# Seven block products in place of eight in a SwiGLU stage, with a changed start

## The chip, the cores and the metric

The kernel runs on one core of one Trainium2 chip. The metric is device time in microseconds (us) of one execution. Engines are named as the profile names them: PE is TensorE (matrix products), PEld its weight loads, DVE is VectorE, ACT is ScalarE, POOL is GpSimd, SP is SyncE, which here only issues DMAs.

## The reference, cut to what matters

Input `x` is 32 sequences of 128 tokens with 512 features; `cond` holds one vector of 128 numbers for each sequence. Four layers follow each other. The last one ends in the feed-forward part that the change rewrites.

```python
x = _L0_cond_ref(...)   # layer norm, * weight + bias, + tanh(cond @ lin_w.T + lin_b)
x = _L1_cond_ref(...)   # x*scale*rsqrt -> 512->2x2048 GELU-gated product, int8-like rounding,
                        # ternary down_w (2048->512): wq = clip(round(w*s), -1, 1)/s, s = 1/mean|w|
x = _L2_cond_ref(...)   # adapter 512->128->512 whose weights depend on the sequence
# _L3: attention with 16 heads of 32 inside each sequence, then
def _swiglu(x, gate_w, hidden_w, out_w, out_b):
    return silu(x @ gate_w.T) * (x @ hidden_w.T) @ out_w.T + out_b    # 512 -> 2048 -> 512
return x + f_alpha * _swiglu(_ada_rmsnorm(x, t, ffn_gamma_w, ffn_beta_w), ...)
```

## The kernel before, in words

A tile is one sequence: 128 tokens by 512 features. Matrix products of full precision are made of three products of rounded numbers: a value is split in `hi` (rounded) and `lo` (the rest), and `product3` issues hi*hi, hi*lo and lo*hi into the same PSUM bank.

Three phases follow each other on all engines, each with its instructions written out for every engine in its own block; order on an engine is the order of the text, and engines meet only in semaphores.

- `phase_a` (layers 0 and 1): one tile per round. On PE a round is `up(t, 0..3)` (24 matmuls of 512 columns each) and `down(t-1)` (16 matmuls with the ternary weights `down_q`). It starts with loads of the conditions, of the up weights in four parts `j` (`up_raw`, 2 MB each) and of the down weights. ACT makes `up_hi[j]`, DVE `up_lo[j]`. DVE also sums |w| of the down weights in four parts (`magnitude`), takes the mean and rounds the weights to -1, 0, 1 (`ternary`, three instructions for a part). The first tile needs a row of shifts that is computed, stored to DRAM (`row_dram`) and loaded back broadcast to all partitions.
- `phase_b` (layer 2 and attention): one tile `t` per round, with the softmax of tile t-1 and the output of tile t-2 beside it. Rounds 4 to 27 are a loop. The last rounds, from `LAST_ROUNDS` = 31 on (31, 32, 33), are issued from `phase_c` with pieces of its own preparation put between (`fill`).
- `phase_c` (the SwiGLU): eight groups of four tiles (512 tokens), 16 feature blocks `j` of 128 in a group. For each block PE makes gate and hidden, each 4 chunks of 128 features times `product3` = 12 matmuls of 512 columns, and then the `down` product of the block before (12 matmuls into four output banks). ACT makes SiLU, `d_hi`, `s_hi`; DVE the product and `s_lo`; POOL `d_lo`. The split weights of all 16 blocks stay in SBUF. The four tiles of the next group are normalized, transposed on PE and split during a group. After the last block of a group DVE takes the four output banks, adds `out_b`, multiplies by alpha and adds the residual.

## Time and profile before

| | us |
|---|---|
| median of 3 runs (lowest, highest) | 2771.17 (2768.12, 2771.66) |
| the profiled execution: its own time | 2773.2 |
| its span in the trace | 2771.4 |
| PE busy | 2678.0 (97%) |
| DVE, ACT, POOL busy | 1228.4, 1026.5, 709.0 |
| chain that ended last: PE | 92% |
| mean granted TensorE clock | 0.982 |

The page of the profile in 40 slices of 69 us, in tenths of busy time (PEclk in tenths of the full clock):

```profile
PE   4899999999999969999999998999999999999998
DVE  3743343443434457777777773322222222222222
ACT  3122222222221156666666664423232323333321
POOL 1111121111212134444444442212112111212112
PEclk7999999999999989999999998999999999999999
DMA  6456666566663231121121123221212212121221
```

Read it from left to right: two slices of start, phase A until slice 14, phase B until slice 24, phase C from slice 25. PE is the engine with a 9 nearly everywhere. The other engines' loads show where they could stand in its way: DVE and ACT at 7 and 6 in phase B, at 2 and 3 in phase C.

### The profile page before, as it was taken

What the parts mean: (1) busy time and instruction counts of PE and PEld (TensorE: products, weight loads), DVE (VectorE), ACT (ScalarE), POOL (GpSimd) and SP (SyncE); (2) the same over time, 40 slices, a digit from 0 to 9 for tenths busy, and PEclk for the clock granted to TensorE, in tenths of its full rate; (3) what the DMA queues carried; (4) which work ended last, traced back from release to release, by engine and by line L of the source; (5) the groups of instructions that cost most, each with busy time, mean ns of one, the idle gap of its engine ahead of it and who ended that gap; (6) DMA issues with size and microseconds to landing.
All of it is one profiled execution on the core that took longest, in us unless ns stands there. A gap on an engine that the chain in (4) does not pass through costs nothing.

```text
span 2771.4 us, 36698 instructions
## 1 busy us (share of the span) xinstructions
PE 2678.0 (97%) x13296; PEld 2065.8 (75%) x13296; DVE 1228.4 (44%) x2035; ACT 1026.5 (37%) x1915; POOL 709.0 (26%) x698
## 2 busy tenths in 40 slices
PE   4899999999999969999999998999999999999998
PEld 3676767767677747777777776888888888888887
DVE  3743343443434457777777773322222222222222
ACT  3122222222221156666666664423232323333321
POOL 1111121111212134444444442212112111212112
PEclk7999999999999989999999998999999999999999
DMA  6456666566663231121121123221212212121221
GB/s 252 111 139 162 171 154 171 138 164 172 154 170 82 54 129 58 58 71 62 57 72 61 57 71 124 69 65 50 80 55 67 66 57 76 46 80 47 88 68 46
DMA packets 293236, 268.33 MB, mean 97 GB/s; under 512 B 210353, under 2 KB 210353, under 8 KB 291185
## 3 DMA queue, kind: packets, MB, share of 16 engines
q1 hardware_dynamic: 292704, 265.82, 33.4%
q8 instruction: 87, 1.43, 0.2%
q10 hardware_dynamic: 400, 0.72, 0.1%
q14 instruction: 45, 0.36, 0.0%
HBM read 207.57 MB, written 42.14 MB: 90 GB/s over the span
## 4 chain that ended last, share of the span: by engine, by line
PE 92%; DVE 2%; DMA 2%; ACT 1%; issue 1%; POOL 1%; SPq 0%; DVEq 0%; ACTq 0%; POOLq 0%
PE bank L135 26%; PE bank L137 25%; PE bank L136 25%; PE bank L1104 4%; PE bank L691 4%; PE bank L679 2%; PE bank L1142 1%; PE bank L1163 1%; PE bank L1179 1%; DMA c_d_raw<-in_out_t 1%; PE bank L1601 1%; DMA a_hq_t<-a_h_q 1%; PE bank L669 0%; DMA a_early_feature_w<-in_feature_w 0%; DVE a_up_lo L516 0%
## 5 line engine op out<-in xcount | busy, mean ns | idle before, releaser
L135 PE MATMUL bank<-a_up_hi,a_h_hi 128*128 128x512 f32 x1024 | 416.7, 407 | 8.9 <-DVE a_h_lo L541 3.7
L135 PE MATMUL bank<-c_u_hi,c_w_hi 128*128 128x512 f32 x1024 | 403.8, 394 | 0.0
L137 PE MATMUL bank<-c_u_hi,c_w_lo 128*128 128x512 f32 x1024 | 401.2, 392 | 0.0
L137 PE MATMUL bank<-a_up_hi,a_h_lo 128*128 128x512 f32 x1024 | 401.2, 392 | 0.0
L136 PE MATMUL bank<-c_u_lo,c_w_hi 128*128 128x512 f32 x1024 | 401.1, 392 | 0.0
L136 PE MATMUL bank<-a_up_lo,a_h_hi 128*128 128x512 f32 x1024 | 400.4, 391 | 0.0
L1502 DVE TENSOR_TENSOR c_prod<-bank,c_prod 128x512 f32<-128x512 f32 x128 | 88.6, 692 | 642.3 <-PE bank L137 642.3
L1384 POOL TENSOR_TENSOR c_d_lo<-c_d_raw,c_d_hi 128x512 fp32r<-128x512 f32 x128 | 164.8, 1288 | 780.3 <-ACT c_d_hi L1428 780.3
L523 DVE TENSOR_TENSOR a_hidden<-bank,a_hidden 128x512 f32<-128x512 f32 x128 | 88.5, 691 | 472.1 <-PE bank L137 472.1
L135 PEld LDWEIGHTS bank<-a_up_hi,a_h_hi 128*128 128x128 f32 x1024 | 193.5, 189 | 103.7 <-issue 53.7
L395 ACT ACTIVATE a_hidden<-bank 128x512 f32<-128x512 f32 x128 | 76.5, 598 | 438.1 <-PE bank L137 426.9
L1425 ACT ACTIVATE c_prod<-bank 128x512 f32<-128x512 f32 x128 | 76.6, 598 | 431.9 <-PE bank L137 430.9
L137 PEld LDWEIGHTS bank<-a_up_hi,a_h_lo 128*128 128x128 f32 x1024 | 193.2, 189 | 42.4
L137 PEld LDWEIGHTS bank<-c_u_hi,c_w_lo 128*128 128x128 f32 x1024 | 192.0, 187 | 43.8
L136 PEld LDWEIGHTS bank<-c_u_lo,c_w_hi 128*128 128x128 f32 x1024 | 192.2, 188 | 42.2
L135 PEld LDWEIGHTS bank<-c_u_hi,c_w_hi 128*128 128x128 f32 x1024 | 192.2, 188 | 42.1
L136 PEld LDWEIGHTS bank<-a_up_lo,a_h_hi 128*128 128x128 f32 x1024 | 193.7, 189 | 37.7
L136 PE MATMUL bank<-c_d_lo,c_s_hi 128*128 128x512 f32 x512 | 199.9, 390 | 0.0
L135 PE MATMUL bank<-c_d_hi,c_s_hi 128*128 128x512 f32 x512 | 199.6, 390 | 0.0
L137 PE MATMUL bank<-c_d_hi,c_s_lo 128*128 128x512 f32 x512 | 199.3, 389 | 0.0
L868 POOL TENSOR_TENSOR b_prob<-b_prob,b_inv 128x512 f32<-128x512 f32 x128 | 133.4, 1042 | 229.6 <-DVE b_inv L1042 228.6
L1433 ACT ACTIVATE c_s_hi<-c_prod 128x512 fp32r<-128x512 f32 x128 | 80.6, 630 | 240.4 <-DVE c_prod L1502 240.4
(188 smaller groups left out, 4586.9 us busy)
## 6 DMA issues: line engine op xcount, KB each, us to landing
a_ring<-in_gen_t SPq DMA_DIRECT2D x128, 512.0 KB, 4.6
c_d_raw<-in_out_t SPq DMA_DIRECT2D x128, 256.0 KB, 2.9
gen_dram<-a_stage SPq DMA_DIRECT2D x128, 128.0 KB, 5.0
a_x<-in_x SPq DMA_DIRECT2D x32, 256.0 KB, 4.4
a_raw_up_raw<-in_up_t SPq DMA_DIRECT2D x4, 2048.0 KB, 19.8
x_dram<-a_x SPq DMA_DIRECT2D x32, 256.0 KB, 3.0
b_first_adapter<-gen_dram SPq DMA_DIRECT2D x16, 512.0 KB, 3.8
b_adapter<-gen_dram SPq DMA_DIRECT2D x16, 512.0 KB, 3.9
```

The lines of the kernel that those rows point to most:

```text
L135: nc.tensor.matmul(out, a[0], b[0], start=first, stop=False)
L136: nc.tensor.matmul(out, a[0], b[1], start=False, stop=False)
L137: return nc.tensor.matmul(out, a[1], b[0], start=False, stop=last)
L395: nc.scalar.activation(hidden[:, j * 512:(j + 1) * 512], gate_bank[j % 2][:, :], ACT.Gelu)\
L523: nc.vector.tensor_tensor(part, val_bank[j % 2][:, :], part, ALU.mult).then_inc(s["hid"], 1)
L691: done = nc.tensor.matmul(y_bank[:, :], hq_t[:, f, :], g.down_q[:, f, :], start=(f == 0), stop=(f == Q - 1))
L868: nc.gpsimd.tensor_tensor(prob[c % 2][:, :, :], prob[c % 2][:, :, :], inv[c % 2][:, :].unsqueeze(2).to_broadcast([P, HC, P]), ALU.mult)\
L1104: last = nc.tensor.transpose(dst[:, c * P:(c + 1) * P], src[:, c * P:(c + 1) * P], g.ident[:, :])
L1384: nc.gpsimd.tensor_tensor(d_lo[j % 2][:, :], d_raw[j % 2][:, :], d_hi[j % 2][:, :].bitcast(F32), ALU.subtract).then_inc(s["d_lo"], 1)
L1425: nc.scalar.activation(prod[:, :], b_gate[:, :], ACT.Silu).then_inc(s["silu"], 1)
L1433: nc.scalar.activation(s_hi[j % 2][:, :], prod[:, :], ACT.Copy).then_inc(s["s_hi"], 1)
L1502: nc.vector.tensor_tensor(prod[:, :], b_hid[:, :], prod[:, :], ALU.mult).then_inc(s["prod"], 1)
```

## The change

**The last stage.** Eight tiles now make a set: two halves of 512 tokens. For a feature block of 128, gate and hidden of both halves are a 2x2 block product: the weights A11, A12 (gate, first and second 256 features of the input) and A21, A22 (hidden), the inputs B11, B21 (first half) and B12, B22 (second half). Instead of eight block products the kernel makes seven (the Strassen-Winograd form), with S1 to S4 as sums of weight blocks and T1 to T4 as sums of input blocks. A `unit` is one feature block of one set: 7 terms of 6 matmuls of 512 columns. Intermediate sums are read from PSUM: ACT copies bank `b_x` three times in a unit (`p1s`, `u2s`, `u3s`) while it goes on accumulating, DVE adds them to other banks, PE waits for each copy (`cp`) ahead of the next term. POOL makes the second half's product (`second`). In a set 16 units come first, each with the down block of the unit before, for the first half; then 17 down blocks in a row: the last of the first half and the 16 of the second half (its hidden values lie in `s2`). There are 4 sets, 64 units.

**Weights.** The split weights now are seven blocks of 256 columns (1792 columns, hi and lo) for each unit and are held for two units only. In set 0 they are made: load (512 KB), POOL's four sums (`combine_w`), ACT's `weights_hi`, DVE's `weights_lo`, then stored to DRAM (`keep_w`); in sets 1 to 3 they are loaded back (`load_w`, 4 DMAs, 1.8 MB a unit).

**The end of phase B.** `LAST_ROUNDS` is 29: rounds 29 to 33 are issued from phase C. Eight squares are in rounds 29 and 30, eight normalizations, transposes and adaptions in round 31 (`extra`), the seven `hi` and the eleven DVE instructions for the inputs in round 32.

**Second tiles.** The residual sums of the second half are made by POOL inside the units and stored back (`load_ahead`, `ahead`, `store_ahead`).

**The start.** `up_raw` parts 1 to 3 are issued once the first shift has landed; ACT makes `up_hi[1]` ahead of the first tile's square and takes over `magnitude`; DVE makes the row of shifts ahead of the conditions, and the mean and the rounding of the down weights later in round 1; PE's matmul for the mean stands behind `up(1, 1)`. An unused bf16 identity is gone.

```diff
-LAST_ROUNDS = NT - 1
+LAST_ROUNDS = NT - 3
...
-        for j in range(2):
-            sp.dma_start(up_raw[:, j, :, :, :], a["up_t"][j, :, :, :, :]).then_inc(g.landed[j], 16)
-        load_x(Tile(0, 1))
-        for j in range(2, J):
+        for j in range(J):
+            if j == 1:
+                load_x(Tile(0, 1))
+                sp.wait_ge(s_shift[0], 16)
             sp.dma_start(up_raw[:, j, :, :, :], a["up_t"][j, :, :, :, :]).then_inc(g.landed[j], 16)
...
+        def magnitude(k):
+            part = slice(k * Q // C, (k + 1) * Q // C)
+            act.wait_ge(g.parts[k], 16)
+            nc.scalar.activation(g.down_q[:, part, :].rearrange("p q d -> p (q d)"),
+                                 down_raw[k % 2][:, :, :].rearrange("p q d -> p (q d)"), ACT.Abs,
+                                 accum_out=w_sum[:, k:k + 1]).then_inc(s_wsum, 1)
...
-                magnitude(0)
-                magnitude(1)
...
-            if t.i == 1:
-                ternary(0)
             multiply(t, 0)
             if t.i == 0:
                 weights_lo(3)
+            multiply(t, 1)
             if t.i == 1:
+                mean()
+                dve.wait_ge(s_wq, 4)
+                dequantize(p)
+                ternary(0)
                 ternary(1)
-            multiply(t, 1)
-            if t.i == 0:
-                magnitude(2)
+            multiply(t, 2)
+            if n.exists:
+                h_lower(n)
             if t.i == 1:
                 ternary(2)
-            multiply(t, 2)
-            if n.exists:
-                h_lower(n)
-            if t.i == 0:
-                magnitude(3)
-            if t.i == 1:
                 ternary(3)
             fill()
             multiply(t, 3)
 
         first_tile = Tile(0, 0)
+        token_stats(first_tile)
         rows_first()
-        conditions()
-        token_stats(first_tile)
         wait(dve, s["stats"], first_tile, 1, 1)
         nc.vector.bn_aggr(stats[0][:, 6:8], stats[0][:, 0:6]).then_inc(s["meanvar"], 1)
         rows_last()
         layer_norm(first_tile)
+        conditions()
         weights_lo(0)
+        h_lower(first_tile)
         weights_lo(1)
-        h_lower(first_tile)
         run(body)
...
+            up(t, 1)
+            generate(t, 1)
...
+    A11, A12, A22, S1, S2, S3, S4, A21 = range(8)
+    B11, B21, B22, T1, T2, T3, T4 = range(7)
+    order = (B11, T1, B21, T2, T3, T4, B22)
+    combos_in_order = (("t", 0), ("lo", B11), ("lo", T1), ("t", 1), ("lo", B21), ("lo", T2), ("t", 2), ("t", 3),
+                       ("lo", T3), ("lo", T4), ("lo", B22))
+    slots = [k % 2 if k % (2 * Q) < Q else (k - Q) % (2 * Q) % 3 for k in range(2 * Q * SETS)]
...
+        def load_raw(j):
+            sp.wait_ge(s["w_lo"], j)
+            w = a["ffn_w"][j, :, :, :, :]
+            sp.dma_start(wf[:, 0:2, :].rearrange("p m f -> p (m f)"),
+                         w[:, 0, :, :].rearrange("p c f -> p (c f)")).then_inc(s_raw, 16)
+            for c, m in ((0, A21), (2, A22)):
+                sp.dma_start(wf[:, m, :], w[:, 1, c:c + 2, :].rearrange("p c f -> p (c f)")).then_inc(s_raw, 16)
+
+        def keep_w(j):
+            for n, x in enumerate((w_hi, w_lo)):
+                sp.dma_start(g.w_dram[j, n, :, :], x[j % 2][:, :, :].rearrange("p m f -> p (m f)").bitcast(F32))\
+                    .then_inc(s_kept[j % 2], 16)
+
+        def load_w(u, parts=range(4)):
+            if 0 in parts:
+                sp.wait_ge(s["y"], used_by(u))
+            for i in parts:
+                x, m, end = (w_hi, w_lo)[i // 2], (0, 4)[i % 2], (4, 7)[i % 2]
+                sp.dma_start(x[u % 2][:, m:end, :].rearrange("p m f -> p (m f)").bitcast(F32),
+                             g.w_dram[u % Q, i // 2, :, m * KH:end * KH]).then_inc(s_w[u % 2], 16)
+
...
+        def combine_w(j):
+            pool.wait_ge(s_raw, 48 * (j + 1))
+            for n, (to, x, y, op) in enumerate(((S1, A21, A22, ALU.add), (S2, S1, A11, ALU.subtract),
+                                                (S3, A11, A21, ALU.subtract), (S4, A12, S2, ALU.subtract))):
+                if n in (1, 3):
+                    pool.wait_ge(s["sw"], 4 * j + n)
+                nc.gpsimd.tensor_tensor(wf[:, to, :], wf[:, x, :], wf[:, y, :], op).then_inc(s["sw"], 1)
...
+        def second(u):
+            pool.wait_ge(s["silu2"], u + 1)
+            nc.gpsimd.tensor_tensor(s2[u % Q][:, :], s2[u % Q][:, :], g2[:, :], ALU.mult).then_inc(s["s2"], 1)
...
+        def copy(u, n, to):
+            act.wait_ge(s["xz"], 5 * u + (1, 3, 4)[n])
+            act.wait_ge(s[("c11", "c12", "c22")[n]], u)
+            nc.scalar.activation(to[:, :], b_x[:, :], ACT.Copy).then_inc(s["cp"], 1)
...
+                u, k = Q * e + j, 2 * Q * e + j
+                if j:
+                    hidden_hi(k - 1)
+                if j == 0:
+                    down_hi(k)
+                copy(u, 0, p1s)
+                if more and 1 <= j <= 8:
+                    square(8 * (e + 1) + j - 1, junk[:, :])
+                if j:
+                    silu(u - 1, g2, "c12", "silu2")
+                if e == 0 and j + 1 < Q:
+                    weights_hi(j + 1)
+                copy(u, 1, u2s)
+                silu(u, g1, "c11", "silu1")
+                if more and 2 <= j <= 9:
+                    adapt(8 * (e + 1) + j - 2)
+                copy(u, 2, u3s)
+                if more and 1 <= j <= 8:
+                    normalize(8 * (e + 1) + j - 1)
+                if more and j == Q - 1:
+                    upper(e + 1, 0)
+                    upper(e + 1, 1)
+                down_hi(k + 1)
...
+        def first_combos(i):
+            for n in ((0, 1, 2), (3, 4, 5, 6), (7, 8, 9, 10), ())[i]:
+                combos(0, n)
...
+        for t in rounds[:2]:
+            last.vector(t)
+        last.vector(rounds[2], extra=normalize)
+        dve.wait_ge(last.s["v_ps"], NT)
+        dve.wait_ge(last.s["adp"], NT)
+        last.vector(rounds[3], first_combos)
+        dve.wait_ge(last.s["score"], (NT - 1) * C)
+        last.vector(rounds[4])
+        weights_lo(0)
+        dve.wait_ge(last.s["x3"], NT)
...
+                add_gate1(u)
+                if e == 0 and j + 1 < Q:
+                    weights_lo(j + 1)
+                if e and 1 <= j < 5:
+                    finish(2 * e - 1, j - 1)
+                add_hidden2(u)
+                if more and j == Q - 1:
+                    combos(e + 1, 0)
+                    combos(e + 1, 1)
+                multiply(u)
+                add_gate2(u)
...
+        def term(u, m, n, to, first):
+            if u % Q == 0:
+                pe.wait_ge(s["u_lo"], 7 * (u // Q) + order.index(n) + 1)
+            for c in range(2):
+                part = slice(c * P, (c + 1) * P)
+                pairs = ((w_hi, u_hi), (w_hi, u_lo), (w_lo, u_hi))
+                for i, (w, x) in enumerate(pairs):
+                    done = nc.tensor.matmul(to[:, :], w[u % 2][:, m, part], x[n][:, c, :], start=first and c + i == 0,
+                                            stop=c == 1 and i == 2, skip_group_check=not first)
+            return done
+
+        def down(k):
+            pe.wait_ge(s["s_lo"], k + 1)
+            pe.wait_ge(s["d_lo"], k + 1)
+            for q in range(4):
+                if k % Q == 0 and k:
+                    pe.wait_ge(s["ya"], 4 * (k // Q - 1) + q + 1)
+                done = product3(nc, b_out[q][:, :], [x[slot(k)][:, q * P:(q + 1) * P] for x in (s_hi, s_lo)],
+                                [x[slot(k)][:, :] for x in (d_hi, d_lo)], k % Q == 0, k % Q == Q - 1)
             done.then_inc(s["out"], 1)
...
+                u, k = Q * e + j, 2 * Q * e + j
+                if e == 0:
+                    pe.wait_ge(s["w_lo"], j + 1)
+                else:
+                    pe.wait_ge(s_w[u % 2], w_left + 64 * ((u - Q) // 2 + 1))
+                if u:
+                    pe.wait_ge(s["prod"], u)
+                term(u, A11, B11, b_x, True).then_inc(s["xz"], 1)
+                if u:
+                    pe.wait_ge(s["c11"], u)
+                term(u, A12, B21, b_z, True).then_inc(s["xz"], 1)
+                if e + 1 < SETS and 2 <= j <= 9:
+                    transpose(8 * (e + 1) + j - 2)
+                pe.wait_ge(s["cp"], 3 * u + 1)
+                term(u, S2, T2, b_x, False).then_inc(s["xz"], 1)
+                if u:
+                    pe.wait_ge(s["c12"], u)
+                term(u, S1, T1, b_y, True).then_inc(s["y"], 1)
+                pe.wait_ge(s["cp"], 3 * u + 2)
+                term(u, S3, T3, b_x, False).then_inc(s["xz"], 1)
+                if j:
+                    down(k - 1)
+                pe.wait_ge(s["cp"], 3 * u + 3)
+                term(u, A22, T4, b_x, False).then_inc(s["xz"], 1)
+                pe.wait_ge(s["c22"], u + 1)
+                term(u, S4, B22, b_y, False).then_inc(s["y"], 1)
+            for j in range(Q - 1, 2 * Q):
+                down(2 * Q * e + j)

```

What the change does to ACT's order in a block of the last stage. Before, one block of a group in the part that repeats (c_prod is SiLU or product, bank a PSUM bank):

```order
L1425 ACTIVATE c_prod<-bank 128x512
L1428 ACTIVATE c_d_hi_12321<-c_d_raw_12319 128x512
L1433 ACTIVATE c_s_hi_12315<-c_prod 128x512
L89 REGISTER_ALU
L1448 ACTIVATE c_ada<-c_x_in,c_stats_12348 128x512
```

After, one unit of set 0, its tenth (L1600 are the three copies of b_x, L1604 the two SiLUs, L1595 the seven weight blocks of the next unit):

```order
L1621 ACTIVATE c_s_hi_11720<-c_g_11710 128x512
L1600 ACTIVATE c_p1s<-bank 128x512
L1604 ACTIVATE c_g_11711<-c_g_11711 128x512
L1595 ACTIVATE c_w_hi_11728<-c_wf 128x1792
L1600 ACTIVATE c_u2s<-bank 128x512
L1604 ACTIVATE c_g_11710<-c_g_11710 128x512
L1575 ACTIVATE c_uf_11751<-bank,keep_cond_f 128x128 x2
L1575 ACTIVATE c_uf_11753<-bank,keep_cond_f 128x128 x2
L1600 ACTIVATE c_u3s<-bank 128x512
L1611 ACTIVATE c_d_hi_11703<-c_d_raw_11717 128x512
```

Three copies that PE waits for are new, and the copy `u2s` stands behind the 1792 columns of `w_hi`.

DVE's order in round 1 of phase A. Before (L507, L509, L511 are a part of `ternary`, L523 and L525 a `multiply`, L541 the residual of the split input of tile 2):

```order
L535 TENSOR_SCALAR a_x_70<-a_x_70,a_stats_78 128x512
L507 TENSOR_SCALAR a_early_down_raw_86<-a_early_down_raw_86,keep_small 128x2048
L509 TENSOR_SCALAR a_early_down_raw_86<-a_early_down_raw_86 128x2048
L511 TENSOR_SCALAR keep_down_q<-a_early_down_raw_86 128x2048
L523 TENSOR_TENSOR a_hidden<-bank,a_hidden 128x512
L525 TENSOR_REDUCE a_part_max<-a_hidden 128x1
L507 TENSOR_SCALAR a_early_down_raw_87<-a_early_down_raw_87,keep_small 128x2048
```

After, the same place and what follows it:

```order
L544 TENSOR_SCALAR a_x_70<-a_x_70,a_stats_78 128x512
L532 TENSOR_TENSOR a_hidden<-bank,a_hidden 128x512
L534 TENSOR_REDUCE a_part_max<-a_hidden 128x1
L532 TENSOR_TENSOR a_hidden<-bank,a_hidden 128x512
L534 TENSOR_REDUCE a_part_max<-a_hidden 128x1
L502 TENSOR_REDUCE a_quant_83<-bank 128x1
L504 TENSOR_SCALAR keep_small<-a_quant_83 128x1
L507 RECIPROCAL keep_small<-keep_small 128x1
L508 TENSOR_SCALAR keep_small<-keep_small 128x1
L564 TENSOR_TENSOR a_quant_80<-a_quant_80,keep_small 128x1
L516 TENSOR_SCALAR a_early_down_raw_86<-a_early_down_raw_86,keep_small 128x2048
```

The two first multiplies of round 1 moved ahead of the mean (L502) and of the first part of the rounding (L516), and the mean moved behind the quantization of tile 0.

## Rows read from the trace of the kernel before

**Rows 1.** Busy time of each engine by stretch (us), granted clock, DMA share, GB/s.

```profile
0.00:50.94 50.94, 14.10 (x51) 9.94 (x51) 14.74 (x17) 15.22 (x14) 7.02 (x18) 0.64 0.74 291
50.94:111.56 60.62, 50.14 (x202) 40.33 (x203) 51.93 (x59) 15.18 (x25) 10.04 (x12) 0.89 0.37 113
...
1640.00:1689.40 49.40, 36.89 (x221) 26.43 (x220) 29.21 (x50) 27.44 (x56) 14.03 (x18) 0.83 0.18 64
1689.40:2762.20 1072.80, 1071.51 (x4721) 874.23 (x4719) 279.99 (x384) 331.33 (x623) 219.65 (x193) 1.00 0.22 69
```

**Rows 2.** Groups of PE instructions in the last stage: two of seven.

```profile
L135 PE MATMUL bank<-c_u_hi,c_w_hi 128*128 128x512 f32 x1024 | 403.8, 394 | 0.0
...
L1601 PE MATMUL bank<-keep_ident,c_ada 128*128 128x128 f32 x112 | 17.4, 278 | 1.3 <-ACT c_ada L1448 1.2
```

**Rows 3.** PE in order of time: start, duration, name; around a transpose, and its end.

```profile
2005.16 0.39 PE L137 MATMUL bank<-c_d_hi,c_s_lo 128*128 128x512 f32 x1
...
2005.97 0.48 PE L135 MATMUL bank<-c_u_hi,c_w_hi 128*128 128x512 f32 x1
...
2761.84 0.39 PE L137 MATMUL bank<-c_d_hi,c_s_lo 128*128 128x512 f32 x1
```

**Rows 4.** Groups of ACT, DVE and POOL instructions in the last stage: busy, mean ns.

```profile
L1425 ACT ACTIVATE c_prod<-bank 128x512 f32<-128x512 f32 x128 | 76.6, 598 | 431.9 <-PE bank L137 430.9 <-DVE c_s_lo L1504 1.0
...
L1455 ACT ACTIVATE c_ada<-bank,keep_cond_f 128x128 f32<-128x128 f32 x112 | 41.8, 452 | 0.0
...
L1415 ACT ACTIVATE c_w_hi<-c_raw_w_raw 128x1024 fp32r<-128x1024 f32 x14 | 14.7, 1052 | 1.0 <-DMA c_raw_w_raw<-in_ffn_w 1.0
...
L1502 DVE TENSOR_TENSOR c_prod<-bank,c_prod 128x512 f32<-128x512 f32 x128 | 88.6, 692 | 642.3 <-PE bank L137 642.3
...
L1494 DVE TENSOR_TENSOR c_w_lo<-c_raw_w_raw,c_w_hi 128x1024 fp32r<-128x1024 f32 x15 | 18.3, 1218 | 0.0
...
L1384 POOL TENSOR_TENSOR c_d_lo<-c_d_raw,c_d_hi 128x512 fp32r<-128x512 f32 x128 | 164.8, 1288 | 780.3 <-ACT c_d_hi L1428 780.3
```

**Rows 5.** DMA issues in the last stage: size, us to landing; and a busy stretch.

```profile
c_raw_w_raw<-in_ffn_w SPq DMA_DIRECT2D x14, 512.0 KB, 4.8
...
1700.00:1710.00 10.00, 10.00 (x44) 8.05 (x43) 4.16 (x5) 5.26 (x9) 3.35 (x4) 1.00 0.85 314
```

**Rows 6.** The chain that ended last, in the first 50 us.

```profile
25.72 8.37 DMA row_dram<-a_early_row_out
34.11 5.62 DMA a_shift<-row_dram
...
41.88 3.52 ACT a_up_hi L387
45.42 4.43 DVE a_up_lo L516
```

**Rows 7.** The start and round 1 in order of time, PE and ACT.

```profile
50.94 0.80 PE L135 MATMUL bank<-a_up_hi,a_h_hi 128*128 128x512 f32 x1 [3.71 <-DVE a_h_lo L541]
...
95.98 0.72 ACT L430 ACTIVATE a_x_n<-a_x,a_stats 128x512 f32<-128x512 f32 x1 [0.55 <-POOL a_stats L380]
...
111.56 5.87 PE L691 MATMUL bank<-keep_down_q,a_hq_t 128*128 128x512 bf16 x16 [5.25 <-DVE keep_down_q L511]
```

**Rows 8.** The last attention rounds: DVE's row that ends rounds 29, 30, 31 and 33.

```profile
1615.22 0.69 DVE L1091 TENSOR_TENSOR b_y_alpha<-bank,b_alpha 128x512 f32<-128x512 f32 x1 [0.23 <-PE bank L137]
...
1636.02 0.69 DVE L1091 TENSOR_TENSOR b_y_alpha<-bank,b_alpha 128x512 f32<-128x512 f32 x1 [0.23 <-PE bank L137]
...
1658.70 0.68 DVE L1091 TENSOR_TENSOR b_y_alpha<-bank,b_alpha 128x512 f32<-128x512 f32 x1
...
1689.64 0.69 DVE L1091 TENSOR_TENSOR b_y_alpha<-bank,b_alpha 128x512 f32<-128x512 f32 x1 [5.58 <-PE bank L137]
```

**Rows 9.** DVE and POOL beside each other as the last stage starts.

```profile
1690.25 1.22 DVE L1494 TENSOR_TENSOR c_w_lo<-c_raw_w_raw,c_w_hi 128x1024 fp32r<-128x1024 f32 x1
...
1690.41 2.22 POOL L893 TENSOR_TENSOR b_x<-b_x,b_y_alpha 128x512 f32<-128x512 f32 x1 [10.25 <-DVE b_y_alpha L1091]
```

850 lines of the change are left out of this document (478 added, 372 removed).

## The prediction, made before the changed kernel ran

> **What bounds the kernel now.** I read the page first, then busy time by stretch, then the waits of PE at the seams. The page has PE busy 97% of the span and on 92% of the chain. By stretch [rows 1] the last stage runs from 1689.40 to 2762.20, 1072.8 us of which PE is busy 1071.5 at clock 1.00: nothing else bounds it, so what counts there is the number of matmuls. The stretches in which PE is not full are the start (14.1 of 50.9 us, then 50.1 of 60.6) and the last attention rounds (36.9 of 49.4 us, clock 0.83). All parts of the change touch one of these three.
>
> **Price of a matmul.** The last stage holds 4608 matmuls of 512 columns: 3072 for gate and hidden (three groups of 1024 as in [rows 2]) and 1536 for down. It holds 28 tile transposes (x112 in four each). One transpose takes 2005.97 - 2005.16 = 0.81 us from start to start in place of 0.23, so 0.58 us [rows 3]; 28 make 16.2. The rest, (1072.8 - 16.2) / 4608, is 0.2293 us a matmul. Six (a term) take 1.38 us, twelve (a down block) 2.75, and a unit of 42 + 12 takes 12.4.
>
> **Part 1, seven products for eight.** 64 units x 42 = 2688 in place of 3072 matmuls; down stays at 1536. 4224 x 0.2293 = 968.5, and 24 transposes (eight move into the attention rounds) 13.9: 982.4 in place of 1072.8, so **-90**. The matmuls keep their shape, and no engine but PE is near its limit. ACT has in a unit three copies and two SiLUs at 0.60, two splits at 0.63, and beside them at most 3.1 of preparation: about 7.4 of 12.4 us. DVE has five instructions at 0.69 to 0.79, POOL two at 1.3 [rows 4].
>
> **Part 2, waits within a unit.** I laid the unit out with these durations and 0.2 us from a matmul's last issue to its reader. Copy 1 may start at 1.6 and ends at 2.2; PE wants it at 2.75. Copy 2 may start at 4.3, PE wants it at 5.5. Copy 3 may start at 7.1 and PE wants it behind the down block, at 9.6. The product that frees b_x ends 0.4 before PE needs the bank. So a unit in sets 1 to 3 waits for nothing. What is exposed is at the joints of a set. Behind unit 15 the down block has no other work ahead of it: product, s_hi and s_lo follow each other after the bank is full, 1.7 us. Between the first and second half's down blocks PE waits for DVE to empty an output bank, 1.0. In unit 0 no down block covers copy 3, 0.9. With some 0.4 for the crowded DVE behind the four scalings this is 4 us a set: **+16**. If the covers hold less well than I drew, each 0.1 us in a unit is 6.4 in all.
>
> **Part 3, set 0's weights.** Seven blocks are 1792 columns: on ACT 1.75 x 1.05 = 1.8 us, on DVE 1.75 x 1.22 = 2.1 us; a 256-column sum on POOL is about half of 1.29, four in a chain about 3 us; the load of 512 KB took 4.8 [rows 4, 5]. That is a loop of 11.7 us through one buffer against a unit of 12.4 to 13: it fits, but hardly. On ACT the 1.8 us stand ahead of copy 2. With SiLU and square ahead they end at 5.4, so copy 2 at 6.0, wanted at 5.5 (6.1 where a transpose stands between). I take **+4** for 15 units; with the loop late by 1 us it would be +15. At the start of the set nothing is ahead: weights of unit 1 are only loaded behind the last attention output, about 1693, and are split at 1703 while PE stands in unit 0 ahead of copy 2; **+6** for units 0 to 2.
>
> **Part 4, streamed weights.** In sets 1 to 3 a unit loads 2 x 128 x 1792 x 4 bytes = 1.84 MB, and with down weights, inputs and residuals 2.6 MB: 210 GB/s over 12.4 us. The trace shows 314 GB/s at share 0.85 with the same kind of load [rows 5] and 69 GB/s at 0.22 as the stage's mean [rows 1], which is 314 to 370 at full share. A unit's weights are asked for a whole unit ahead and take about 6 us at that rate. Cost nothing; the cover is some 4 us, and if it is gone the excess counts 48 times.
>
> **Part 5, the attention rounds at the end.** Round 30 takes 1636.02 - 1615.22 = 20.8 us, round 31 22.7, rounds 32 and 33 together 30.9 [rows 8]. Into rounds 29 and 30 come four squares each, by the 0.60 of a copy and some more for reading out the sum about 3 us on ACT ahead of copies that PE wants; round 31, which had four squares, is 1.9 longer than round 30 although it has no next tile. I take +1.5 each. Round 31 gets eight transposes, eight adaptions (28 took 41.8 us of ACT [rows 4], so 12) and loads that are issued only when a transpose has freed a buffer, two of them behind PE's value product: +5. Round 32 gets eleven DVE instructions of 1.2 us, each (1024 columns, as c_w_lo), where it carried four of half the size before, in a chain that DVE is part of twice: +6. Then PE waits for the first weights' residual, 2.1 us behind the row at 1689.64, where before it went on at once: +3. In all **+17**, between +8 (all in gaps: PE idles 12.5 us there) and +28.
>
> **Part 6, the start.** Now the shifts are stored at 25.72 behind the features' product and take 8.4 and 5.6 us amid 8 MB of weights; then ACT splits part 1 (3.5) and DVE (4.4) ahead of h_lo [rows 6]. In the change the row is ready at about 13, its return at about 23, as the bulk is held back until then. The bulk then counts: part 1 lands at about 30 (2 MB at 400 GB/s and 2 us), ACT splits it until 34, and square, norm, transpose, h_hi, h_lo bring PE's first matmul to about 40.6 in place of 50.94 [rows 7], -10. In round 1 part of this goes back: PE's matmul for the mean now waits for all four magnitudes on ACT, of which two (2048 columns each, so about half of the 3.5 us of 4096 and the reading of the sum, 2) come only behind x_n of tile 2, which was at 95.98, some 16 us into the round. That puts the mean 7 us later into it than before, and the rounding of the weights with it. I reckon the first `down` at 35 us into round 1 in place of 32: +3. Together **-7**, between -12 and +2.
>
> **Sum.** -90 + 16 + 4 + 6 + 17 - 7 = -54. Against the profiled execution's 2773.2 that is 2719. The median of the runs is 2.0 below that execution: **2717**. The edits not named (identity, residuals of the second tiles: POOL and SP have room) cost nothing.
>
> **Rivals.**
> 1. *The port between DVE and POOL.* POOL's sum took 2.22 us where DVE's w_lo ran beside it, about 1.3 being the price of such an instruction [rows 4, 9]; for some 0.9 us it stood still. POOL now has second, d_lo, and in set 0 combine_w, all with DVE instructions that read two SBUF tiles beside them. If POOL's chain in set 0 slips by 1 us, the 15 units are late by about as much behind w_hi, and each middle of a set by the wait for d_lo: +15 to +20, 2735. Against it: in sets 1 to 3 POOL is busy 3 of 12 us. The Trainium skill, SBUF — State Buffer, section on the shared port pair, says that a DVE instruction with two SBUF inputs and a POOL instruction that reads SBUF exclude each other entirely for their whole length. The trace agrees at this one place.
> 2. *Joints and covers cost nothing.* If the seams hide as before (PE waits of 1.2 us in all of the old stage), and rounds 29 to 32 take it in their gaps: -90 + 6 + 8 - 10 = -86 against the joint's least cost of +8: 2694.
> 3. *The streamed weights bind, slower than before.* Place: sets 1 to 3, PE waits for the load at a unit's start. It decides from 13.5 us a unit, that is below 192 GB/s for 2.6 MB: then the 48 units give back 54 us. At 170 GB/s a unit is 15.3, +139: 2856. For it: stretches of phase A moved 113 GB/s at share 0.37 [rows 1], which is 305 at full share, already lower than 370; here reads and broadcasts mix. Against it: 305 is far above 192.
> 4. *It does not do what it says*: more waits than counted in every unit, 0.5 us or more in 64, eat 32 us: 2749. For it: PE waits six times within a unit where it waited twice in a block.
>
> **Chances.** Forecast 0.57 (own range 2705 to 2730), rival 1 0.15, rival 2 0.10, rival 4 0.12, rival 3 0.04, both rival 3 in small and 4 together, so near no change, 0.02. The range goes from 2693 to 2750. This kernel's measurement tells 0.2%, 5.5 us, from nothing: faster 0.94, same 0.02, slower 0.04.
>
> **What would show it.** Right: the last stage at 1008 us by stretch, PE full in it outside four gaps of 1 to 2 us a set; PE's first 512-column matmul of phase A at 40 to 42; the last stage begins at about 1689 - 7 + 14. Wrong: PE waits for `c_w` DMAs in sets 1 to 3 (rival 3); POOL instructions in the stage with means well above 1.3 and PE waits for ACT's copy 2 in set 0 (rival 1); waits named at copies or at the product in every unit (rival 4). If the whole-unit covers fail, the sum's second term is wrong; if round 1 of phase A stalls for the mean by more than 10 us, its last.

## The result, and the profile after

The changed kernel takes 2749.95 us, the median of 4 runs (2748.18 to 2754.33); before took 2770.5 beside it. The ratio is 0.9925, with a 95% interval of 0.9911 to 0.9938: faster by 20.6 us where 54 were forecast. The direction was right, the size was not: the time lies above the forecast's own range of 2705 to 2730.

The profiled execution took 2748.22 us, its span 2746.4, mean granted clock 0.982. The page of it, as the one shown of before (40 slices of 69 us):

```profile
PE   5899999999999969999999995999999999999998
DVE  4643444434434457777777775454632453263225
ACT  4222222222221156666666673654454445343333
POOL 2121111111212134444444443675334232432333
PEclk7999999999999999999999998999999999999999
DMA  6456666566663141112112122765565547554643
```

The last stage now carries DMA at 3 to 7 tenths where it had 1 to 2, the other engines at 2 to 7 where they had 1 to 3, and PE is still at 9: no other engine has become the bound. One slice, the 25th, where attention meets the last stage, has fallen to 5.

The stretches around it (start:end, length, busy time of PE, its loads, DVE, ACT, POOL, clock, DMA share, GB/s) answer to [rows 1]:

```profile
1700.00:1740.00 40.00, 30.29 (x105) 22.53 (x105) 12.69 (x12) 13.60 (x20) 15.78 (x16) 0.85 0.72 262
1740.00:2700.00 960.00, 940.27 (x4067) 753.36 (x4066) 409.56 (x466) 416.63 (x740) 404.66 (x371) 1.00 0.57 195
```

The seams, PE in order of time (start, duration, what, idle time before it and who ended it), answer to [rows 7, 8]:

```profile
39.03 0.79 PE L136 MATMUL bank<-a_up_hi,a_h_hi 128*128 128x512 f32 x1 [2.39 <-DVE a_h_lo L550]
...
978.90 5.00 PE L697 MATMUL bank<-keep_down_q,a_hq_t 128*128 128x512 bf16 x16 [12.28 <-DMA a_hq_t<-a_h_q]
...
1694.42 1.11 PE L1129 MATMUL bank<-keep_ident,b_prob 128*128 128x128 f32 x4 [9.05 <-POOL b_prob L877]
...
1705.91 0.77 PE L1844 MATMUL bank<-c_u_hi,c_w_hi 128*128 128x512 f32 x1 [2.91 <-DVE c_w_lo L1722]
1706.48 0.63 PE L1844 MATMUL bank<-c_u_lo,c_w_hi 128*128 128x512 f32 x1
1706.90 0.63 PE L1844 MATMUL bank<-c_u_hi,c_w_lo 128*128 128x512 f32 x1
...
1711.91 0.50 PE L1844 MATMUL bank<-c_u_hi,c_w_hi 128*128 128x512 f32 x1 [1.67 <-ACT c_p1s L1600]
1718.25 0.50 PE L1844 MATMUL bank<-c_u_hi,c_w_hi 128*128 128x512 f32 x1 [3.28 <-ACT c_u2s L1600]
```

The last stage begins at 1705.91 and PE's last product ends at 2737.3: 1031.4 us, where before took 1072.8 [rows 1] and the forecast was 1008. What lies behind it, 9.1 us, is as before. So 23 us of the miss are in the last stage, and 6 between 978.90 (the last `down` of phase A, 7.0 us sooner than before, as forecast) and 1705.91.

PE's waits in the stage, from 1735 on (in total, times, longest), are these:

```profile
PE bank L136 <- DVE c_s_lo L1728: 10.8, 10, 1.4
PE bank L136 <- DVE c_al L1761: 3.5, 4, 0.9
PE bank L136 <- DVE c_third_s_lo L1728: 2.6, 3, 0.9
PE bank L1844 <- ACT c_u3s L1600: 2.1, 3, 0.7
PE bank L1844 <- ACT c_u2s L1600: 0.5, 1, 0.5
```

They are 19.5 us, and but for the last row they stand at the joints of the four sets (with their units 0) and in the `down` stretches. The forecast had 20 here, but shared out otherwise: 16 for the joints, which took 19.0, and 4 for the units of set 0, which took 0.5. With the 6.8 us of units 0 to 2 (1.67, 3.28, 0.69, 1.16) the idle times are 26.3 us against 26 forecast. So the missing 23 us are not in the idle times at all. They are seen only when one counts from start to start of PE's matmuls. In time order, at three places, two of before (odd group, even group) and one of after:

Before, an odd group:

```profile
1900.03 0.39 PE L135 MATMUL bank<-c_u_hi,c_w_hi 128*128 128x512 f32 x1
...
1901.85 0.39 PE L137 MATMUL bank<-c_u_hi,c_w_lo 128*128 128x512 f32 x1
```

Before, an even group:

```profile
2059.90 0.39 PE L135 MATMUL bank<-c_u_hi,c_w_hi 128*128 128x512 f32 x1
...
2062.00 0.40 PE L135 MATMUL bank<-c_u_hi,c_w_hi 128*128 128x512 f32 x1
```

After:

```profile
1899.63 0.39 PE L1844 MATMUL bank<-c_u_lo,c_w_hi 128*128 128x512 f32 x1
...
1901.97 0.39 PE L1844 MATMUL bank<-c_u_hi,c_w_lo 128*128 128x512 f32 x1
```

These are 8 steps of 0.2275 us, 9 of 0.2333, 10 of 0.234. Counted over the whole stage (steps under 0.30 us), after has 4084 with a mean of 0.2322; before has 0.2269 in groups 1, 3, 5, 7 and 0.2317 in groups 0, 2, 4, 6, the mean of which, 0.2293, was the price of a matmul in the forecast. I had seen the mean only.

One thing more is hidden in the idle times. PE's 0.39 us for a matmul overlap the next one, so a wait of 1.67 us shows between two starts that lie 2.06 apart, where a stream has 0.23: it costs 1.83. The 27 steps over 0.5 us cost 31.2 us in this way, against 26.3 of idle time.

### The profile page after: what moved, and what is told of

The parts are those of the page before. It is cut to its first block, busy times and chain, and to the rows that moved or that the text cites. A ratio compares the mean times of both kernels' runs of the same rounds, so it can differ in the third digit from the quotient of the medians.

```text
span 2746.4 us, 36490 instructions
## 1 busy us (share of the span) xinstructions
PE 2613.1 (95%) x12881; PEld 1993.6 (73%) x12912; DVE 1389.8 (51%) x2147; ACT 1156.1 (42%) x2107; POOL 938.8 (34%) x913
## 4 chain that ended last, share of the span: by engine, by line
PE 86%; DVE 5%; DMA 3%; ACT 2%; issue 2%; POOL 1%; SPq 1%; ACTq 0%; DVEq 0%; POOLq 0%
PE bank L1844 22%; PE bank L136 17%; PE bank L138 16%; PE bank L137 16%; PE bank L1129 4%; PE bank L697 4%; PE bank L685 2%; PE bank L1167 1%; PE bank L1189 1%; PE bank L1207 1%; DVE c_s_lo L1728 1%; DMA c_d_raw<-in_out_t 1%; DVE c_u_lo L1710 1%; DMA a_raw_up_raw<-in_up_t 1%; DMA a_hq_t<-a_h_q 1%
## 5 line engine op out<-in xcount | busy, mean ns | idle before, releaser
L1844 PE MATMUL bank<-c_u_hi,c_w_hi 128*128 128x512 f32 x896 | 358.2, 400 | 12.3 <-ACT c_u2s L1600 5.0
L1844 PE MATMUL bank<-c_u_lo,c_w_hi 128*128 128x512 f32 x896 | 354.7, 396 | 0.0
L1844 PE MATMUL bank<-c_u_hi,c_w_lo 128*128 128x512 f32 x896 | 354.4, 396 | 0.0
L1503 POOL TENSOR_TENSOR c_s<-c_s,c_g 128x512 f32<-128x512 f32 x64 | 83.2, 1300 | 404.7 <-ACT c_g L1604 404.7
L1844 PEld LDWEIGHTS bank<-c_u_hi,c_w_hi 128*128 128x128 f32 x896 | 169.4, 189 | 55.1 <-ACT c_u2s L1600 6.7
L1844 PEld LDWEIGHTS bank<-c_u_hi,c_w_lo 128*128 128x128 f32 x896 | 169.4, 189 | 39.9
L136 PE MATMUL bank<-c_d_hi,c_s_hi 128*128 128x512 f32 x432 | 173.0, 401 | 14.5 <-DVE c_s_lo L1728 10.8
L138 PE MATMUL bank<-c_d_hi,c_s_lo 128*128 128x512 f32 x432 | 170.6, 395 | 0.0
L137 PE MATMUL bank<-c_d_lo,c_s_hi 128*128 128x512 f32 x432 | 170.4, 395 | 0.0
L136 PE MATMUL bank<-b_wt_hi,b_ada_hi 128*128 128x512 f32 x384 | 156.4, 407 | 0.7 <-DVE b_ada_lo L1110 0.7
```

What stands on the lines that cost most here:

```text
L136: nc.tensor.matmul(out, a[0], b[0], start=first, stop=False)
L137: nc.tensor.matmul(out, a[0], b[1], start=False, stop=False)
L138: return nc.tensor.matmul(out, a[1], b[0], start=False, stop=last)
L1503: nc.gpsimd.tensor_tensor(s2[u % Q][:, :], s2[u % Q][:, :], g2[:, :], ALU.mult).then_inc(s["s2"], 1)
L1844: done = nc.tensor.matmul(to[:, :], w[u % 2][:, m, part], x[n][:, c, :], start=first and c + i == 0, stop=c == 1 and i == 2, skip_group_ch ...
```

## The experiments

Each was timed beside the kernel before (medians 2770.65 to 2771.72). Two theories for the step of PE stood against each other: P, how the two operands lie to each other in the partition, and T, the traffic of DMAs and the other engines.

**e1: before, with other addresses.**

```diff
-    sb.at = last.ada_at
+    sb.at = last.ada_at + 64      # u_lo0, u_hi0, y, x_res, alpha; stats moved ahead to make room
```

> The kernel before; only addresses in the last stage change: the gate/hidden inputs of the even tile groups (u_hi0, u_lo0) and what stands behind them lie 64 bytes higher, so that their offset in the partition is the same as that of the weights w_hi, w_lo counted modulo 512 bytes, as it already is for the odd groups. In the trace of before the matmuls of the odd groups follow each other every 0.2268 us, those of the even groups every 0.2317. Theory P (the step from matmul to matmul depends on how the two operands lie to each other): the even groups fall to 0.2268, 2304 x 0.0049 = 11 us less in the last stage, 1061.5 in place of 1072.8, time about 2759. Rival T (the step depends on the traffic of the DMAs and the other engines, or on something else that alternates by group): stage 1072.8, time 2770.

Measured: 2760.69 us (2759.10 to 2763.15), ratio 0.9966 (0.9953 to 0.9978). The 4551 steps under 0.30 us have a mean of 0.2269, and no stretch of 67 us is off it by more than 0.0002: the two levels are gone. Nine steps in the stretch of the second fence above:

```profile
2059.78 0.39 PE L135 MATMUL bank<-c_u_hi,c_w_hi 128*128 128x512 f32 x1
...
2061.82 0.39 PE L135 MATMUL bank<-c_u_hi,c_w_hi 128*128 128x512 f32 x1
```

64 bytes of address gave 10 us, with the same instructions in the same order. T can't explain that; P stands. The trace of before also says which products it was. In its even groups gate and hidden, whose inputs alone lay elsewhere, step at 0.233; the `down` products, whose operands did not move, at 0.231 for their first five and at 0.227 from the sixth on.

**e2: the changed kernel, with other addresses.**

```diff
-    stats = [sb(f"stats{i}", [P, 8]) for i in range(LOOP)]     # 4 x 32 bytes, ahead of q_s
     q_s, k_s = sb("q_s", [P, D]), sb("k_s", [P, D])
...
     y_alpha = sb("y_alpha", [P, D])
+    stats_at = Plan(nc, 192224, "b")
+    stats = [stats_at(f"stats{i}", [P, 8]) for i in range(LOOP)]
```

> The changed kernel; only addresses change: the four small statistics tiles (128 bytes) that lay between the inputs u, d and the operands w, s in the partition are put elsewhere, so that all operands of the last stage's matmuls have the same offset modulo 512 bytes. Now 4224 matmuls follow each other every 0.2322 us. Theory P (placement): 0.2268 as in the odd groups of before, 4224 x 0.0054 = 23 us less in the last stage, 1008 in place of 1031, time 2727. Rival T (the streamed weights and the extra work of the other engines slow the reading of operands): step and time stay, 0.2322 and 2750.

Measured: 2731.6 us (2730.34 to 2734.95), ratio 0.9862 (0.9847 to 0.9877), which does not touch the changed kernel's interval. The step is 0.2272 over 4071 steps under 0.30; the stage takes 1016.2 us in place of 1031.4 and begins 0.8 sooner (the attention up to round 28 is 1.8 us shorter, its round 31 is 1.3 longer). The medians differ by 2.4 us more than the two profiled executions, which I can't place. 18 of the 23 us expected came: the step fell nearly as forecast, but a wait for copy 2, behind the weights of unit 2, grew from 1.16 to 4.20 us (below, e7).

**e8: another difference of addresses.**

```diff
+    sb.at += 128
     q_s, k_s = sb("q_s", [P, D]), sb("k_s", [P, D])
```

> The changed kernel with 128 bytes of padding, so that the stationary operands w_hi, w_lo, s_hi, s_lo differ from the moving ones by 256 bytes modulo 512 (in the changed kernel by 128, in e2 by 0). Theory P1 (only the same offset modulo 512 is fast): step 0.232 us, time about 2750. Theory P2 (the period is 256 or less, or only odd multiples of 64 or 128 cost): step 0.227, time about 2731.

Measured: 2730.07 us (2729.03 to 2730.63), ratio 0.9852 (0.9837 to 0.9867), step 0.227. So P2: a difference of 256 bytes is as good as none. What was slow here are a difference of 128 (after) and of 64 (before, even groups: 448 modulo 512); what was fast are 0 and 256. The changed kernel holds a check of this within itself: the third pair of `down` buffers (`c_third`) lies ahead of the small tiles, so its two operands have the same offset. Between blocks of `down` at 0.233 its blocks step at 0.229, and at 0.227 in their tenth and eleventh matmul. By the kernels' allocation the fast pairs (inputs, weights) lie at 416 and 416, 256 and 256, 256 and 0 modulo 512, the slow ones at 352 and 416, 256 and 384. So 416 and 256 stand on both sides, which speaks for the difference; that 352 and 384 are slow places by themselves was not tested.

The attention shows that this is not a rule for every product. There `wt` with `ada` steps at 0.230 where the offsets differ by 64 (before) and at 0.234 where they differ by 96 (after, e2, e8). But `k` with `q`, at equal offsets in all of these kernels, takes 0.231 to 0.233 and not 0.227.

**e10: no streamed weights.** Sets 1 to 3 compute with the weights that set 0 left.

```diff
-                if e and 1 <= j < Q - 1:
-                    load_w(u + 1)
...
-                    load_w(Q * (e + 1) + j // 4, [j % 4])
...
-                    pe.wait_ge(s_w[u % 2], w_left + 64 * ((u - Q) // 2 + 1))
```

> The kernel of e2 without the loads of weights for sets 1 to 3 (64 to 128 KB rows of w_hi and w_lo, 1.84 MB a unit; these sets compute with the weights left from set 0, so the output is not the reference's). My forecast costs these loads at nothing. Theory: 2731, within 3 us of e2, step from matmul to matmul 0.227 as there. Rival (the traffic of 200 GB/s slows PE's reading or delays other loads and residuals): 5 us or more less, 2726 or below.

Measured: 2723.54 us (2721.70 to 2728.76), ratio 0.9829 (0.9816 to 0.9843), so 8 us less than e2, where I had expected none. The same 100 us of e2 and of e10:

```profile
2100.00:2200.00 100.00, 96.63 (x420) 77.90 (x419) 47.53 (x55) 39.46 (x65) 37.36 (x32) 1.00 0.57 198
```

```profile
2100.00:2200.00 100.00, 96.57 (x420) 78.05 (x419) 48.11 (x56) 39.77 (x66) 37.98 (x33) 1.00 0.24 77
```

The traffic falls from 198 to 77 GB/s and PE does the same 420 matmuls in the same busy time; the step over the stage is 0.2273 against 0.2272. PE's reading is not slowed by the loads. The Trainium skill, SBUF — State Buffer, section "Who interferes with whom", says that DMAs and engines have separate doors to the SBUF and that PE waits on nobody; for the loads the two traces agree with that. The stage is 4.8 us shorter by the two traces (1011.4 and 1016.2), mostly in shorter waits in the `down` stretches (c_s_lo and c_third_s_lo 9.5 us in place of 13.5). The way there is in the trace of the changed kernel too:

```profile
1951.15 0.63 ACT L1611 ACTIVATE c_d_hi<-c_d_raw 128x512 fp32r<-128x512 f32 x1 [4.43 <-DMA c_d_raw<-in_out_t]
1952.34 1.36 DVE L1728 TENSOR_TENSOR c_s_lo<-c_s,c_s_hi 128x512 fp32r<-128x512 f32 x1 [2.29 <-ACT c_s_hi L1621]
1953.76 0.50 PE L136 MATMUL bank<-c_d_hi,c_s_hi 128*128 128x512 f32 x1 [0.71 <-DVE c_s_lo L1728]
```

The down weights `d_raw` come late beside the stream (a median of 5.9 us from issue to landing in e2, 2.8 in e10), ACT waits for them ahead of `s_hi`, and DVE's `s_lo` follows, here at twice its 0.68 us beside POOL's `d_lo`. ACT waits for `d_raw` 23.6 us in e2 and 6.5 in e10. The remaining 3 us I can't place: e10's profiled execution was the slowest of its five. My term 4, cost nothing, was too low by 5 to 8 us.

**e3: the start undone.** The whole of `phase_a` as before, the rest as changed.

```diff
-        for j in range(J):
-            if j == 1:
-                load_x(Tile(0, 1))
-                sp.wait_ge(s_shift[0], 16)
+        for j in range(2):
+            sp.dma_start(up_raw[:, j, :, :, :], a["up_t"][j, :, :, :, :]).then_inc(g.landed[j], 16)
+        load_x(Tile(0, 1))
+        for j in range(2, J):
```

> The changed kernel with the start (the whole stage of the feed-forward with rounded weights) as before: order of first loads, of the rounding of the weights, of round 0 and 1. My theory: the start gives 7 us and all of it reaches the end, since the stages behind it follow on PE without a gap: last down product of that stage at 985.9 in place of 978.9, time 2757. Rival: part of the 7 us is taken back further on (or the start disturbs what follows): 2750 to 2753.

Measured: 2757.55 us (2756.17 to 2761.90), ratio 0.9956 (0.9942 to 0.9970), 7.6 us above the changed kernel. The last `down` stands where it should:

```profile
985.65 4.86 PE L693 MATMUL bank<-keep_down_q,a_hq_t 128*128 128x512 bf16 x11 [12.14 <-DMA a_hq_t<-a_h_q]
```

The start gives 7 us and all of them arrive.

**e4: DVE's last residuals later.** In the changed kernel PE waits 9.05 us at 1694.42. The sums that `b_prob` needs stood on DVE behind three residuals of the first set, of which one is shown:

```profile
1688.02 1.74 DVE L1710 TENSOR_TENSOR c_u_lo<-c_tm,c_u_hi 128x1024 fp32r<-128x1024 f32 x1
...
1691.35 0.68 DVE L1116 TENSOR_TENSOR b_y_alpha<-bank,b_alpha 128x512 f32<-128x512 f32 x1
1691.95 0.67 DVE L1056 TENSOR_REDUCE b_total<-b_prob 128x4 f32<-128x512 f32 x1
```

```diff
-            for n in ((0, 1, 2), (3, 4, 5, 6), (7, 8, 9, 10), ())[i]:
+            for n in ((0, 1, 2), (3, 4, 5, 6), (7,), ())[i]:
...
-        last.vector(rounds[4])
+        last.vector(rounds[4], rest_combos)     # combos 8, 9, 10 behind the sums
```

> The changed kernel; the last three residuals of the first set's inputs (DVE, 1024 columns each) come one attention round later, behind the sums of the last chunk of probabilities. In the trace PE waits 9.05 us at 1694.42 for POOL's b_prob of that chunk, whose sums came on DVE at 1691.95, behind these residuals (1686.49 to 1691.35) and y_alpha. Theory: this is the excess of my term for the last rounds (+23.5 in place of +17); PE's first matmul of the last stage moves from 1705.9 to about 1701, time 2745. Rival: the chain runs over y_alpha, POOL's slow sums of 256 columns or the weights' residual (c_w_lo, for which PE waits at the stage's start), and the first matmul moves by under 2 us: 2748 to 2750.

Measured: 2751.05 us (2749.21 to 2753.84), ratio 0.9933 (0.9919 to 0.9946): no gain. The rival was right. In e4 the sums are early (DVE), but POOL's own queue then holds the chain:

```profile
1690.13 0.67 DVE L1056 TENSOR_REDUCE b_total<-b_prob 128x4 f32<-128x512 f32 x1
```

```profile
1687.79 4.91 POOL L1492 TENSOR_TENSOR c_wf<-c_wf 128x256 f32<-128x256 f32 x4
1692.66 2.25 POOL L902 TENSOR_TENSOR b_x<-b_x,b_y_alpha 128x512 f32<-128x512 f32 x1
1694.87 2.02 POOL L877 TENSOR_TENSOR b_prob<-b_prob,b_inv 128x512 f32<-128x512 f32 x1
```

PE's wait became 8.40 in place of 9.05. POOL's three rows take 9.2 us here; without DVE beside them the four sums took 3.04 (at 1712.94 in the changed kernel), the addition 1.26 and `b_prob` 1.04, together 5.3. So 4 us of it come with DVE's instructions of two SBUF inputs beside POOL's, my rival 1, and DVE's residuals are stretched too (1.74 for 1.22).

**e5: both queues cleared.** From here on the kernels build on e2.

```diff
-        last.gpsimd(rounds[3], lambda: combine_w(0))
-        last.gpsimd(rounds[4])
+        last.gpsimd(rounds[3])
+        last.gpsimd(rounds[4], lambda: combine_w(0))
...
-        last.vector(rounds[4])
-        weights_lo(0)
+        last.vector(rounds[4], first_lower)     # weights_lo(0) behind o_lo
+        for n in (8, 9, 10):
+            combos(0, n)
```

> The kernel of e2 with another order in the last two attention rounds: POOL's four sums for the first weights come behind the last chunk's b_prob instead of ahead of it, ACT's w_hi behind the last o_hi, DVE's w_lo ahead of the last y_alpha, and the last three residuals of the inputs behind it. In e4 these residuals alone went later and the first matmul of the last stage came no sooner: b_prob then stood behind POOL's sums (4.91 us) and the addition of x3 (2.25). Theory Q (two in-order queues, DVE's and POOL's, hold the same chain, and both must be cleared): PE's wait for b_prob falls from 9.0 to about 3, the wait for c_w_lo (2.9) goes; first matmul of the last stage at about 1697 to 1699 in place of 1705.2, time 2725. Rival: something else takes its place (ACT's b_prob_t, the cold clock of PE, the later residuals in unit 0): first matmul later than 1702, time 2729 to 2732.

Measured: 2725.53 us (2720.76 to 2727.32), ratio 0.9836 (0.9822 to 0.9849), 6 less than e2:

```profile
1687.36 1.11 PE L1131 MATMUL bank<-keep_ident,b_prob 128*128 128x128 f32 x4 [3.60 <-POOL b_prob L879]
...
1697.83 0.47 PE L1853 MATMUL bank<-c_u_hi,c_w_hi 128*128 128x512 f32 x1 [1.09 <-DVE b_y_alpha L1118]
```

The wait is 3.60 and the stage begins at 1697.83 where e2's began at 1705.16. Theory Q fits: clearing DVE's queue alone gave nothing (e4), clearing both freed the chain. POOL's sums alone were not moved.

**e6 and e7: loads ahead, order within a unit.** e6 issues the first `d_raw` and the raw weights of unit 1 ahead of the last attention store. e7 adds:

```diff
-                if e == 0 and j + 1 < Q:
-                    weights_hi(j + 1)
                 copy(u, 1, u2s)
                 silu(u, g1, "c11", "silu1")
+                if e == 0 and j + 1 < Q:
+                    weights_hi(j + 1)
```

and loads the last two `x_in` ahead of the raw weights.

> The kernel of e5; in SP's order the first load of d_raw and the raw weights of unit 1 come ahead of the last attention store instead of behind it (d_raw gets a place that is free by then). In e2 PE waits in unit 0 for ACT's c_p1s 2.1 us (ACT stands at the split of d_raw, whose load landed at about 1710) and twice for c_u2s, 1.7 and 4.2 us (ACT's w_hi ahead of it waits for POOL's sums, and these for the load). Theory: two of these three waits go, 4 to 6 us: time 2720. Rival: the loop load, POOL, ACT, DVE of set 0 is itself longer than a unit, the wait only moves to unit 1 or 2: 2724.

Measured: 2720.85 us (2719.46 to 2724.65), ratio 0.9824 (0.9811 to 0.9838), 4.7 less. The waits for c_p1s and c_u2s in unit 0 shrank (3.71 and 0.97 to 2.33 and none), but one did not:

```profile
1724.46 0.79 PE L1855 MATMUL bank<-c_u_hi,c_w_hi 128*128 128x512 f32 x1 [5.42 <-ACT c_u2s L1604]
```

> The kernel of e6 with two more moves: the loads of the last two x_in go ahead of the raw weights (PE waited 2.8 us for c_x_in at 1656.7), and in set 0 ACT makes w_hi of the next unit behind copy 2 and the SiLU instead of ahead of copy 2. Theory: 2 us from the first, all waits for c_u2s in set 0 from the second (some 2 us): 2716. Rival: w_hi 1.8 us later makes PE wait for c_w_lo at each of 15 units, 0.5 us or more each: 2727 or above.

Measured: 2714.71 us (2712.35 to 2715.55), ratio 0.9795 (0.9782 to 0.9809), 6 less than e6. That row has become

```profile
1726.52 0.50 PE L1853 MATMUL bank<-c_u_hi,c_w_hi 128*128 128x512 f32 x1 [0.92 <-DVE c_s L1745]
```

and no wait for c_w_lo came in its place, but in unit 0 the one for c_u3s grew from 0.69 to 1.98. By the traces the stage is 6.3 us shorter and round 31 3.2; what lies ahead of round 29 took 4.9 more in e7's profiled execution, which I can't explain. PE wanted copy 2, not the weights; `w_hi` stood ahead of it on ACT and was itself waiting for POOL's sums.

**e9: half the adaptions.** The trace has round 31 at 33.4 us (1630.09 to 1663.51) where before had 22.7.

```diff
+                for c in (0, 2):      # first set only: two blocks of 128 with one factor
+                    done = nc.scalar.activation(uf[...][:, 0:2, col], b_tr[:, c * P:(c + 2) * P]...
```

> The changed kernel with half of the adaptions' instructions left out for the first set (8 x 2 of 256 columns with one factor for two blocks, in place of 8 x 4 of 128; the output is not the reference's). Round 31 of the attention took 33.4 us in the changed kernel where it took 22.7 before; my forecast put +5 on it. Theory A (ACT's adaptions stand ahead of what PE wants): about 8 x 0.7 us less work, of which at least half shows: round 31 at 28 to 31 us, time 2745. Rival B (the round is long because each x_in is loaded only when the transpose before the last has freed its buffer, and because of the transposes on PE): round 31 at 33, time 2750.

Measured: 2749.77 us (2747.80 to 2752.77), ratio 0.9922 (0.9909 to 0.9936), the changed kernel's time; round 31 took 33.1. Theory A falls: at most some tenths are the adaptions'. PE's longest waits in this round, changed kernel:

```profile
PE bank L1829 <- DVE c_x_in L1696: 3.2, 1, 3.2
PE bank L1829 <- ACT c_uf L1575: 2.3, 2, 1.3
PE bank L1129 <- ACT b_k_s L971: 1.6, 1, 1.6
```

With half the adaptions c_uf fell to 1.4 and c_x_in rose to 3.5; in e7, with the loads ahead, c_x_in is 1.4 and the round 31.9. The eight transposes share one bank and two buffers, so each waits for the one before. By stretch PE is busy 23.9 us in the round where before had 21.1 (clock 0.95 and 1.00); the other 8 of the 11 us are waits. Which of them hang on the loads of x_in and which on the chain through the bank stays open.

**e11 and e12: two more differences moved, and a wait put off.** e11 takes the DVE instructions 6 and 7 for the inputs (`combos`) out of round 32 into the gap ahead of the last o_lo, and three of ACT's splits behind `w_hi`. e12 lets ACT and DVE start the last stage without waiting for the last attention store.

> The kernel of e7; two differences of the first set's inputs (DVE, 1.2 us each) go from the next to last attention round into the gap of the last one ahead of o_lo, and three of ACT's splits (1.04 us each) behind w_hi. Theory (DVE's order in round 32 is what PE waits for): the two y_alpha of rounds 32 and 33 come 2 to 2.5 us sooner, time 2712. Rival: PE waits for ACT's c_p1s in unit 0 by as much more, since three splits now stand ahead of it: 2715.

Measured: 2712.28 us (2708.93 to 2714.20), ratio 0.9788 (0.9775 to 0.9802): 2.4 less than e7, inside both intervals. By the trace round 32 fell from 22.4 to 20.35 us, round 33 rose from 11.4 to 12.4, and c_p1s rose from 2.3 to 2.7. Theory and rival both hold a part.

> The kernel of e11; at the last stage's start ACT and DVE no longer wait until the last attention tile is stored: DVE waits for it in unit 8, where it first writes to that place, and ACT's split of d_raw comes behind copy 1. In e7 PE waits 2.3 us for c_p1s at 1704.5. Theory: this wait goes, 2 to 3 us less than e11: 2709. Rival: copy 1 is late for another reason (ACT's splits ahead of it), 2712.

Measured: 2713.34 us (2708.70 to 2714.26), ratio 0.9790 (0.9777 to 0.9804): no gain. The wait for c_p1s went, and this came in unit 1:

```profile
1713.90 0.50 PE L1859 MATMUL bank<-c_u_hi,c_w_hi 128*128 128x512 f32 x1 [2.52 <-ACT c_u2s L1602]
```

The rival's time came, by another way than it said. e11 is the fastest version, not to be told from e12: 2712.28, 37.7 us below the changed kernel (medians) and 2.1% below before.

## Why the prediction was wrong in size, point by point

- **Part 1, seven products (-90)**: the count was right (4224 matmuls), the price was not. 0.2293 was a mean over two levels, 0.2269 and 0.2317, of one stage; the new layout puts all matmuls at 0.2322, so 4224 x 0.0029 = 12 us were lost against it. This is the failed step: I called the matmuls unchanged ("keep their shape") and never asked whether their step was one. e1, e2 and e8 show the cause: the placement of the operands. The price of a transpose was wrong the other way: I read 0.81 us from one row, but most of the 28 take 0.59, so 24 cost 8.6 us over the stream and not 13.9.
- **Part 2, joints (+16), and part 3's +4**: 20 forecast, 19.5 of idle time by the trace, but this is partly luck. The waits named are there, each a little shorter (c_s_lo 1.38 for 1.7, c_al 0.88 for 1.0, c_u3s 0.69 for 0.9). Those inside the `down` stretch, up to three a set (in set 0 1.00, 0.71 and 0.88), were not foreseen beyond the 0.4 for a crowded DVE, and the 15 units of set 0 cost 0.5 and not 4. "A unit in sets 1 to 3 waits for nothing" holds, unit 0 apart.
- **Part 3, start of set 0 (+6)**: the waits are as drawn, 1.67 + 3.28 + 0.69 + 1.16 = 6.8 us. What the sum had no term for is what PE does behind a gap. Part of it is the clock. PE had waited 9.05 and 2.91 us ahead of the stage and 3.28 within it, and behind these gaps it takes steps of 0.43 (1706.48 to 1706.90 above), at the lower of its two levels, 1.2 GHz. The granted clock (third number from the end) was 0.54 and 0.62:

```profile
1706.00:1709.00 3.00, 3.00 (x8) 2.38 (x9) 0.00 (x0) 0.00 (x0) 0.79 (x1) 0.54 0.27 96
1718.00:1722.00 4.00, 3.06 (x8) 1.99 (x9) 2.46 (x2) 3.22 (x5) 0.00 (x0) 0.62 1.02 371
```

The stage has 16 such steps, all by 1726, which cost 3.1 us; before has none. The other part is not the clock, which is 1.00 in 1740:2700: 72 more steps of 0.3 to 0.5 us, most of them the first behind a transpose (0.32) or a wait (0.34), cost 7.4 us, where before has 29 steps for 2.6, and each wait costs 0.16 more than its idle time. The Trainium skill, TensorE: Matmul & The Clock Gate, section "Wait — 56ns, not 53.3ns?", gives 426.7 ns from start to start for 512 columns at 1.2 GHz and 215.7 at 2.4 GHz. The first agrees with the 0.43 here; the second with the bf16 matmuls of phase A's `down` (0.216 in most), but the fp32r ones take 0.2267 in their fastest stretches.
- **Part 4, streamed weights (0)**: too low by 5 to 8 us (e10), and not by PE's reading or a wait for the weights, but by the down weights that land late beside them.
- **Part 5, attention rounds (+17)**: measured +23.5 (1689.40 to 1705.91 is +16.5, of which the start gave -7.0), inside the bounds of 8 to 28. Rounds 29 and 30 cost 0.5 each, not 1.5; rounds 31 and 32 cost 10.7 and 10.9, not 5 and 6; round 33 took 2.3 less, and the wait for the first weights was 2.91 where I had 3. Of round 32 and what follows, e5 and e11 show the cause: the chain through DVE and POOL. Of round 31 it is partly open.
- **Part 6, the start (-7)**: -7.0 in the trace, 7.6 by e3. Of its two halves each was 2 us too small, and by luck they cancel: the first matmul came at 39.03, 11.9 sooner where I had 10, and by the first `down` (104.77 for 111.56) 5.1 of it were given back where I had 3.
- **Rival 1**, the port: its mechanism is there, but not in the 15 units: at the seam (e4: 4 us) and in the `down` stretches (the 1.36 us of `s_lo` above). **Rival 4** named the time, 2749, and not the mechanism: no unit waits. Its 0.5 us a unit would have shown as waits; what there is, 0.003 us in each of 54 matmuls, shows in none, so its time came by luck. **Rivals 2 and 3** did not occur; the sum written for rival 2, -86, gives 2685 and not 2694.

The sum, against -54: step 12; clock 3; what waits cost beyond their idle time (5) and the slower steps behind them (7), less the 5 of the transposes, together 7; attention 6.5. This is 28.5 of the 29 us by which the profiled execution missed (2748.2 for 2719). The streams' 5 to 8 us are in this partly, as waits in the `down` stretches, within the 20 us that I had for waits.
